# Moving the wh product behind the attention product in a pipelined graph-attention stage

### What does this kernel compute?

```python
def gnn(h, adj, W, a):                      # h = layernorm(x)
    Wh = jnp.einsum('bnf,fo->bno', h, W)
    s_i, s_j = Wh @ a[:Fout, 0], Wh @ a[Fout:, 0]
    e = leaky_relu(s_i[:, :, None] + s_j[:, None, :], 0.2)
    e = where(adj > 0 or eye, e, -inf)
    return elu(einsum('bij,bjo->bio', softmax(e), Wh))
x = x + gnn(layernorm(x), adj, W, a)
x = x + ffn(layernorm(x), ...)              # top 2 of 8 experts, gelu
```

### What does the change do?

On TensorE, the product `wh = hT x w_gnn` of a group no longer ends the slot in which `hT` was made. It is issued one slot later, behind the scores, the transposes of `p`, the logits and the attention product. On ScalarE the ELU exponent moves from ahead of the copy of `xnT` to behind the leaky part (Relu), and the copy of `wh` moves from ahead of the leaky part to behind the cast of `xn`. The normalizing of `h` stays behind the copy of `wh` in slots 0 and later; in slots below 0 it comes ahead of the leaky part.

```diff
         @block.scalar
+            def normalize(g, q):
+                if group(g):
+                    act.wait_ge(s_nbias, g + 1)
+                    if since(g, 2):
+                        act.wait_ge(s_hT_ps, g - 1)
+                    act.nop(nofuse=True)
+                    for b in range(GB):
+                        last = act.activation(h[:, q, b, :], x1_of(g, b), ACT.Identity, bias=nbias[:, q, b:b + 1],
+                                              scale=rinv[:, q, b:b + 1])
+                    last.then_inc(s_h, 1)
...
-                g, q = s, k % 2
-                if group(g):
-                    act.wait_ge(s_hp, g + 1)
-                    act.activation(ex[:, q, :, :], hp[:, q, :, :], ACT.Exp).then_inc(s_ex, 1)
                 g, q = s - 2, k % 2
                 if group(g):
...
                     act.copy(xnT[:, q, :, :], ps_xT).then_inc(s_xT, 1)
-                g, q = s + 2, k % 2
-                if group(g):
-                    act.wait_ge(s_wh_ps, g + 1)
-                    if since(g, 2):
-                        act.wait_ge(s_att_ps, g - 1)
-                    act.copy(wh[:, q, :, :], ps_wh).then_inc(s_wh, 1)
+                if s < 0:
+                    normalize(s + 3, (k + 3) % 2)
                 g, q = s + 2, k % 2
                 if group(g):
                     act.wait_ge(s_s_ps, g + 1)
...
                     act.activation(e_sc[:, q, :, :], ps_s, ACT.Relu, scale=SLOPE - 1.0).then_inc(s_relu, 1)
+                g, q = s, k % 2
+                if group(g):
+                    act.wait_ge(s_hp, g + 1)
+                    act.activation(ex[:, q, :, :], hp[:, q, :, :], ACT.Exp).then_inc(s_ex, 1)
...
                     act.copy(hi[:, :, 0:D - 1], xn[:, q, :, 0:D - 1]).then_inc(s_xn_hi, 1)
-                g, q = s + 3, (k + 3) % 2
-                if group(g):
-                    act.wait_ge(s_nbias, g + 1)
...
+                g, q = s + 2, k % 2
+                if group(g):
+                    act.wait_ge(s_wh_ps, g + 1)
+                    if since(g, 2):
+                        act.wait_ge(s_att_ps, g - 1)
+                    act.copy(wh[:, q, :, :], ps_wh).then_inc(s_wh, 1)
+                if s >= 0:
+                    normalize(s + 3, (k + 3) % 2)
...
         @block.tensor
                         last = pe.matmul(ps_att[:, b, :], pT[:, q, b, :], wh[:, q, b, :], start=True, stop=True)
                     last.then_inc(s_att_ps, 1)
+                g, q = s + 2, k % 2
+                if group(g):
+                    pe.wait_ge(s_hT, g + 1)
+                    if since(g, 1):
+                        pe.wait_ge(s_wh, g)
+                    for b in range(GB):
+                        last = pe.matmul(ps_wh[:, b, :], hT[:, q, b, :], w_gnn[:, :], start=True, stop=True)
+                    last.then_inc(s_wh_ps, 1)
...
                     last.then_inc(s_rank_ps, 1)
-                g, q = s + 3, (k + 3) % 2
-                if group(g):
-                    pe.wait_ge(s_hT, g + 1)
-                    if since(g, 1):
-                        pe.wait_ge(s_wh, g)
-                    for b in range(GB):
-                        last = pe.matmul(ps_wh[:, b, :], hT[:, q, b, :], w_gnn[:, :], start=True, stop=True)
-                    last.then_inc(s_wh_ps, 1)
             phase_a(pe, slot)
```

More of the change, by code:

```diff
@@ L536, in slot @@
                     act.copy(hi[:, :, 0:D - 1], xn[:, q, :, 0:D - 1]).then_inc(s_xn_hi, 1)
-                g, q = s + 3, (k + 3) % 2
+                g, q = s + 2, k % 2
                 if group(g):
-                    act.wait_ge(s_nbias, g + 1)
+                    act.wait_ge(s_wh_ps, g + 1)
                     if since(g, 2):
-                        act.wait_ge(s_hT_ps, g - 1)
-                    act.nop(nofuse=True)
-                    for b in range(GB):
-                        last = act.activation(h[:, q, b, :], x1_of(g, b), ACT.Identity, bias=nbias[:, q, b:b + 1],
-                                              scale=rinv[:, q, b:b + 1])
-                    last.then_inc(s_h, 1)
+                        act.wait_ge(s_att_ps, g - 1)
+                    act.copy(wh[:, q, :, :], ps_wh).then_inc(s_wh, 1)
+                if s >= 0:
+                    normalize(s + 3, (k + 3) % 2)
                 g, q = s - 1, (k - 1) % 2
```

### What does the profiler show before the change?

The page is one execution under the profiler, slowest core; times in us unless marked ns, Lnnn a source line. Parts: engine busy times, 40 slices in busy tenths (PEclk is TensorE's granted clock), DMA queues, the critical chain, the costliest instruction groups (busy, mean ns, idle before and its releaser), DMA issues.

```text
span 878.1 us, 23335 instructions
## 1 busy us (share of the span) xinstructions
PE 665.9 (76%) x6594; PEld 569.7 (65%) x6595; DVE 672.7 (77%) x2419; ACT 553.1 (63%) x1043; POOL 553.0 (63%) x552
## 2 busy tenths in 40 slices
PE   3777777877777786582899999999999999991000
PEld 2666666666666665420798999999999999981000
DVE  4799989998998998774577777777777777771890
ACT  2788877777777786431677777777777777770000
POOL 1016777777677777775187777777777777776000
PEclk9998888897897888555899999999999999996555
DMA  6744111111111111113364444444444444431999
GB/s 173 224 120 134 53 54 47 54 54 54 48 51 53 50 51 54 52 54 102 57 100 93 95 97 97 97 93 95 100 97 95 94 95 99 101 80 53 421 406 285
DMA packets 172245, 92.93 MB, mean 106 GB/s; under 512 B 121208, under 2 KB 160781, under 8 KB 170144
## 3 DMA queue, kind: packets, MB, share of 16 engines
q1 hardware_dynamic: 138656, 49.81, 23.6%
q0 software_dynamic: 16896, 34.12, 12.4%
q10 hardware_dynamic: 16640, 8.39, 3.2%
HBM read 30.74 MB, written 44.73 MB: 86 GB/s over the span
## 4 chain that ended last, share of the span: by engine, by line
issue 26%; POOL 24%; PE 16%; ACT 14%; DVE 10%; DMA 5%; POOLq 1%; SPq 0%; ACTq 0%; DVEq 0%
POOL y_d L481 21%; ACT arena L544 5%; ACT arena L555 5%; PE ps L1056 4%; PE ps L994 3%; POOL rows_d L471 3%; PE ps L996 3%; PE ps L973 3%; DMA w2h<-y_d 2%; ACT arena L496 1%; DVE x L947 1%; DVE x L949 1%; PE ps L992 1%; DVE st L645 1%; ACT arena L529 1%
## 5 line engine op out<-in xcount | busy, mean ns | idle before, releaser
L481 POOL DMA_INDIRECT y_d<-w_stage,y_idx x272 | 290.5, 1068 | 105.5 <-issue 105.2
L471 POOL DMA_INDIRECT rows_d<-row_out,idx x256 | 256.5, 1002 | 106.2 <-issue 84.1
L581 ACT ACTIVATE arena<-ps 128x1024 f32<-128x1024 f32 x136 | 138.9, 1021 | 102.9 <-PE ps L1093 101.7
L1106 PE MATMUL ps<-w2h,arena 128*128 x2176 | 196.8, 219 | 3.1 <-DVE arena L921 3.1
L1106 PE MATMUL ps<-w2l,arena 128*128 x1088 | 190.8, 219 | 0.0
L1106 PEld LDWEIGHTS ps<-w2h,arena 128*128 128x128 f16 x2176 | 164.0, 98 | 11.2 <-issue 4.1
L921 DVE TENSOR_TENSOR arena<-arena 128x1024 f16<-128x1024 f32 x136 | 161.1, 1223 | 12.7 <-ACT arena L585 12.7
L1091 PE MATMUL ps<-w_stage,w1h 128*128 128x256 f16 x544 | 149.0, 274 | 20.7 <-DMA w_stage<-rows_d 18.8
L1092 PE MATMUL ps<-w_stage,w1h 128*128 128x256 f16 x544 | 149.0, 274 | 0.0
L1093 PE MATMUL ps<-w_stage,w1l 128*128 128x256 f16 x544 | 148.9, 274 | 0.0
L585 ACT CAST arena<-arena 128x1024 f16<-128x1024 f32 x136 | 142.2, 1046 | 8.0
(11 more groups left out here) (170 smaller groups left out, 1197.0 us busy)
## 6 DMA issues: line engine op xcount, KB each, us to landing
x<-in_x_dram SPq DMA_DIRECT2D x16, 512.0 KB, 3.9
out_dram<-x ACTq DMA_DIRECT2D x16, 512.0 KB, 6.1
y_d<-w_stage,y_idx POOLq DMA_INDIRECT x272
w_stage<-in_L_ffn_W_dram SPq DMA_DIRECT2D x16, 256.0 KB, 6.0
rows_d<-row_out,idx POOLq DMA_INDIRECT x256, 2.3
w1h<-y_d SPq DMA_DIRECT2D x4, 1024.0 KB, 7.5
w1l<-y_d SPq DMA_DIRECT2D x4, 1024.0 KB, 7.6
w2h<-y_d SPq DMA_DIRECT2D x4, 1024.0 KB, 7.8
```

What stands on the lines that cost most here:

```text
L471: pool.indirect_dma_start(rows_d[:, :], bass.IndirectOffsetOnAxis(ap=idx[:, kg, n:n + 1], axis=0), row_out[:, kg, n % GB, :], None).then_i ...
L481: pool.indirect_dma_start(y_d[:, :], bass.IndirectOffsetOnAxis(ap=y_idx[:, k, c:c + 1], axis=0), yw[:, k % YB, c, :], None, bounds_check=P ...
L581: act.activation(hid(q)[:, v, :], ps_up[:, v, :], ACT.Gelu, scale=1.0 / WS).then_inc(s_gelu, 1)
L1106: last = pe.matmul(ps_y(q)[:, n, :], part(q)[:, c, n * 128:(n + 1) * 128], w[:, v], start=c == 0 and m == 0, stop=c == HC - 1 and m == 2)
```

### What were the times without the change?

| | |
|---|---|
| median of 3 runs | 881.39 us (879.15 to 883.7) |
| the profiled execution | 879.82 us, span 878.1 us |
| busy, share of the span | PE 76%, DVE 77%, ACT 63%, POOL 63% |
| mean granted TensorE clock | 0.857 |
| 100 to 200 us: busy of 100 us | PE 78.20, DVE 91.70, ACT 77.89, POOL 75.42; clock 0.86 |
| 200 to 300 us: busy of 100 us | PE 77.31, DVE 89.71, ACT 76.64, POOL 73.49; clock 0.83 |

### Did it help?

Change in run time: +4.4%.

The changed kernel takes 919.6 us (918.92 to 921.4, 4 runs) against 881.08 us of the kernel before on the same chip: ratio 1.044, 95% interval 1.041 to 1.047. It is 38.5 us slower. The forecast was slower with 898 us and a range up to 925 us: the direction and the range held, the size didn't, for 17 us were forecast.

What follows compares the result with a forecast made beforehand. VectorE was taken to bound routing slots, a ScalarE-TensorE loop the others. At 1.1 us more per pair, 16 pairs add 17 us, with filling and draining 2 us at most: 898 us, range 872 to 925.

Steps and rivals of the forecast that it cites:

- The loop and its price per slot: Attention stage, from one `h` to the next through ScalarE and TensorE: about 1.75 us more per slot where this limits.
- The sum over a pair of slots: Attention stage, one slot with routing and one without: routing absorbs much, leaving 1.1 us more per pair, 17 us over 16.
- The clock: TensorE in the attention stage: mean 0.84 before; the low clock in the score products adds 2 to 3 us per pair.
- The exponent: ScalarE, between one `h` and the next: the moved ELU activation adds about 0.6 us per slot.
- Filling and draining: Start and end of the pipeline: time changes by 2 us at most.
- The other side: Attention stage: earlier scores remove a 2.39 us wait, pairs fall to VectorE's 20 us, about 860 us; faster had chance 0.17.

### Why the kernel got slower, and why the prediction had the size wrong

**The main cause.** The change takes the `wh` product out of the way of the next scores, and lengthens the other half of the same loop by more. The loop is: normalize `h`, transpose, copy `hT`, scores, leaky part, next `h`. At the full clock, in slots without routing, the half from the copy of `hT` to the leaky part fell from 3.79 to 2.81 us, and the half from the leaky part to the next `h` grew from 1.47 to 4.21 us, by two paths at once. One: ScalarE works in order, the copy of `wh` stands ahead of the normalizing, and the product now waits for the copy of `pT` and the attention product; ScalarE waited 1.62 us for it in every slot. Two: the ELU exponent now comes behind the leaky part, VectorE's ELU step waits for it, and `nbias`, which `h` needs, starts 3.3 us behind the start of the leaky part. The proof is in the runs: shortening only the first path (the `wh` product ahead of the attention product) gave 916.1 us, only the second (the exponent back in its place) 914.3 us, both together 874.2 us, against 919.6 us changed and 881 us before. The half in question took 3.55, 3.70 and 2.79 us in these three. The low clock adds to the loss, as told below, but it is not the whole of it: with both paths long and the clock raised to 0.98 by throwaway matmuls the kernel took 899.8 us, and with both short it took 874.2 at 0.92.

**The loop and its price per slot: right, in part by luck.** The prediction named ScalarE's order and priced the loop at 1.75 us more per slot at an equal clock, as the attention product 1.16, the copy of `wh` 0.6 and the exponent 0.6, less the cast 0.6. Slots without routing took 8.35 us at the full clock before and 10.11 after, 1.76 more. But its terms were the durations of single rows, and back to back these steps come faster (1.00 us for the attention product, 0.48 for the copy, 0.52 for the exponent); what that saves was made up by hand-overs between the engines, which it had left out. The 10.55 us that it read for a slot without routing were those of one slot at a granted clock of 0.77; seven of the twelve took 8.35. The sum did not use them.

**The sum over a pair of slots: wrong, and the step that failed.** The prediction then let the routing slot absorb so much that a pair of slots, one with routing and one without, cost only 1.1 us more, and took "no longer than 21 us" at the full clock. Measured over 25 slots, those without routing went from 9.13 to 11.28 us and those with it from 12.24 to 12.62: 2.5 us per pair. Kept wholly at the full clock, by throwaway matmuls in TensorE's gaps, a pair of the changed kernel took 21.98 us. The routing slot did absorb most of its own share: before, ScalarE waited there for VectorE, up to 2.9 us; now the scores come sooner, that wait is gone, and it pays 0.4 us. But the slot without routing has no such wait to give, so its 1.76 us alone are more than the 1.1 forecast for the pair, and the low clock made them 2.1. The routing slot can't pay for its neighbour: the leaky part came 1.9 us sooner there, and `h` 2.3 us later behind it. VectorE doesn't set its pace any more, as far as the waits show: from 100 to 300 us ScalarE waited only for TensorE. The 12.5 pairs of that stretch at 2.5 us are 31 us, and not 14.

**The clock: counted as unchanged, and it wasn't where it matters.** The mean granted clock stayed at 0.84 from 100 to 342 us, as the prediction had it. But the first long score product, 1.02 us at 2.4 GHz and 1.91 at 1.2 GHz, took 1.43 us on average before (over 1.5 us in 11 of 25 slots) and 1.63 after (in 19 of 25): the low clock falls on the loop more often. Of the slots without routing every second one had a granted clock of 0.77 and took 12.4 us and not 10.1. With TensorE given throwaway matmuls in the gaps in which it waits for `h` and `xn` the clock was 0.98 and the kernel took 899.8 us. So about 20 us of the changed kernel's time come from the low clock, part of which the kernel before pays too. The Trainium skill, "TensorE: Matmul & The Clock Gate", section "What's actually happening", says that a gate sets TensorE's clock by how busy the engine has been lately; the run with filled gaps agrees (0.98 against 0.85, more matmuls in less time).

**The exponent: priced as one more activation, 0.6 us, in ScalarE's order.** It is that, but it is also the head of a path through VectorE, which the prediction didn't see. In the change it is hidden behind the slightly longer `wh` path, so leaving it out cost the forecast nothing. It shows as soon as the `wh` path is cut: with `h` normalized ahead of the copy of `wh` the wait for `wh` went, one of 1.48 us for `nbias` came, and the kernel took 929.5 us. With the exponent moved alone in the kernel before, the kernel took 967.4 us, 10% more, over twice the loss of the whole change: the rest of the change (the `wh` product and its copy moved, the filling rule) gives back 48 of the 86 us that the exponent's move costs.

**Filling and draining: "2 us at most", too small.** The 7th copy of `hT` came 5 us later than before, and behind the 32nd another 3.5 us were lost. Without the rule to normalize first while the pipeline fills, the 7th copy came 8 us later still and the kernel took 926.7 us: the rule gains 7 us, and the change loses at the start in spite of it.

**The other side.** The prediction's way to a gain was the scores starting earlier in every slot, with VectorE as the only limit, about 860 us. Of all kernels here only the one with both paths short was faster than before: 874.2 us, ratio 0.992 (0.988 to 0.995). There the gain is in the first slots (the 7th copy of `hT` at 61.8 and not 66.5 us); the later ones take 10.79 us, as before (10.75), though at a granted clock of 0.92 and not 0.85.

### What carries over to other kernels?

In a hand-ordered pipeline, write down for each engine what stands ahead of the step that starts the next turn, and follow every path into that step, through the other engines too. Two paths of nearly equal length hide each other: undoing one shows a new wait of nearly the same size and little or no gain (5 us at most here), and only undoing both gives the time back (45 us). Count each kind of slot by itself: slack in one slot can absorb that slot's price, and a slot without slack pays its own in full whatever its neighbour absorbs. Compare such kernels slot by slot at an equal granted clock, for the clock moved with nearly every edit.

### What did the runs show of the hardware?

Work that nobody needs made the kernel faster: 14 throwaway matmuls a slot raised the granted clock from 0.85 to 0.98 and saved 20 us of 920. The gaps that they filled were at most 2.2 us long, and TensorE was busy for 141 of 200 us; still most of the first long score products (19 of 25) had run at least partly at 1.2 GHz. And where waits were moved but the work was the same, the clock changed too: 0.79 with only the exponent or only the product put back, 0.92 with both, 0.74 with the exponent moved alone. That is a part of why single edits gave less back, or cost more, than their rows promised: with the exponent put back, or with the `wh` product put ahead, no slot from 97 us on ran at the full clock, though the way from the leaky part to `h` was 0.5 to 0.7 us shorter. What in the order of the waits decides the clock is not shown.
